# New due times in the order of a GNN and routed-expert kernel: scatters, gathers, sums and attention steps

## The chip, the cores and the metric

The kernel runs on one core of a Trainium2 chip. The metric is the device time of one execution in microseconds. The engines are TensorE (PE, with its weight loads PEld), VectorE (DVE), ScalarE (ACT), GpSimd (POOL) and SyncE (SP, which here issues plain DMAs).

## The reference, cut to what matters

32 graphs of 256 nodes with 128 features (8192 tokens), float32, pass four layers. Every layer has a layer norm in front and is added to x.

```python
# GNN 0
h = silu(rmsnorm((epsilon * x + adj @ x) @ W1 + b1)) ; out = h @ W2 + b2      # 128 -> 512 -> 128
# experts 0: 8 experts, the best 2 for each token, weights by softmax
out = sum_e w[e] * (gelu(x @ W1[e] + b1[e]) @ W2[e] + b2[e])                  # 128 -> 512 -> 128
# GNN 1: attention
Xp = x @ W_a ; A = Xp @ Xp.T ; mag = norm(A, axis=2) ; A = A / (mag * mag.T)
e = where(A >= 0, A, -0.2 * A) ; att = softmax(where(adj > 0, e, -9e15))
out = elu(att @ x + bias)
# experts 1: 16 experts, the best 2; relu; 128 -> 256 -> 128, then
y = x + moe ; out = (y - mean(y)) / sqrt(var(y) + 1e-5) * gamma + beta
```

## The kernel before

One program covers all four layers. x (`xs`) and its normed copy (`kept`) stay in SBUF, each as 64 tiles of 128 tokens.

**Stages.** Layer 0 (`MlpLayer`) goes graph by graph, to about 246 us. The experts' work is cut into chunks of tokens: 20, 20 and 24 tiles for the first expert layer (chunks 0, 1, 2), 20, 20, 12 and 12 for the second (chunks 3 to 6). For each chunk, `Route` works out where each token's two copies go, so that copies for one expert lie together. POOL scatters the rows of `kept` to DRAM with indirect DMAs (`Scatter.pool`, line 1091, the DMA is line 1098; two for each tile). SP loads the sorted rows (`sync_load`, line 949), which waits for all of the chunk's scatters. TensorE goes over them in tiles of 128 (`Experts.tensor`, line 1008): a transposition (line 984), the first matmuls (line 994), the second ones (line 1002). VectorE adds the bias and gives y (line 1079), SP stores y. Chunks have 47, 47, 55, 55, 55, 39 and 39 such tiles. POOL gathers each token's two y from DRAM: four gathers a graph in `Combine.pool_gather` (line 1128, the DMA is line 1140), or in `LastNorm.pool_gather` (line 1617, the DMA is line 1627). VectorE sums them into x: lines 1167 and 1173 (`sum0`, `sum1`), or 1670 and 1675 (`first`, `moe`). The next norm follows: statistics (1179), aggregate (1186), `var_eps` (1192); POOL's power -1/2 for two graphs (`pool_powers`, line 1143, the power is line 1151); ScalarE's norm.

**Attention** (`Attention`) goes graph by graph in three segments: graphs 0 to 9 and 10 to 19, whose softmaxes are done in pairs to save table loads, and 20 to 31, unpaired. They are woven with the tiles of chunks 1, 2 and 3. Steps that are spoken of: the copy of Xp (line 1497), the score times the magnitudes (`score`, line 1509, for which the next graph's transposition at line 1381 waits), the mask (`penalty`, 1504), the row maximum (`masked`, 1518; `neg_max`, 1526), exp on ScalarE (1465), turning e on TensorE (1414), att @ x (1423), `inv_sum` (1530), c_h (`h`, 1539), then the gate's norm (lines 255, 264, 270, 276 on VectorE, 239 on ScalarE) and logits (231, 285). One POOL instruction a step (line 1365) takes the powers of one graph's magnitudes and another's gate variance; TensorE spreads the magnitudes with line 1404.

**Order.** Each engine has one queue and runs it in order. What stands in it is the merge of many streams by due time. A stream is a generator that yields a due time before each step it issues:

```python
def weave(*streams):                       # line 30
    ...
        entry = min(due, key=lambda d: (d[0], d[1]))
        entry[0] = next(entry[2], None)
class Clock:                               # line 42
    def __init__(self, start, *stretches): # (count, each), (count, each)...
    ...
        return self.at[s] + (step - s) * (self.at[s + 1] - self.at[s])
```

The due time of a step is its clock at (graph, tile or scatter number + lag). Due times are plain numbers and no times on the chip; semaphores guard every dependence, so they set the order in each queue and nothing else. The clocks' starts and steps are the constants from line 1747 on (`SCATTER`, `TILES`, `GATHER`, `COMBINE`, `ATTENTION`, `LAST` and so on: start, then the length of a step), the lags are the `lag` tables of the classes. A `POW` is the lag of the powers in a layer. `ATTENTION` has three lengths: first half, second half, tail.

Of the kernel before, what the change touches and what calls it, by code (L numbers as in the profile page):

```python
# [289 lines left out]
class MlpLayer:  # L290
# [4 lines left out]
    lag = dict(load=-1.49, stats=0.04, meanvar=0.06, var_eps=0.49, neg_mean=1.35, xln=1.6, adj_turn=0.86, adjT=0.96,  # L295
               agg=2.01, aggT=2.19, quad=2.83, prod=2.85, hid_ps0=2.39, ss=2.98, sumsq=3.03, x_b2=3.39, hid_ps1=3.35,
               spread=3.05, rms=3.45, hid0=3.64, hid1=3.7, silu0=4.03, silu1=4.05, out=4.49, x=4.74, gate_stats=4.86,
               gate_meanvar=4.88, gate_var_eps=4.98, gate_neg_mean=5.23, gate_xln=5.48, gate_turn=5.73, gate_xT=5.77,
               gate_sum=6.01, logits=6.07)
    POW = 0.37  # L300
# [801 lines left out]
class Combine:  # L1102
# [4 lines left out]
    lag = dict(sum0=0.23, sum1=0.4, stats=0.81, meanvar=1.02, var_eps=1.1, powers=1.13, neg_mean=1.45, xln=1.73)  # L1107
# [124 lines left out]
class Attention:  # L1232
# [4 lines left out]
    lag = dict(adj_load=-0.3, turn=0.37, xT=0.59, xp=0.87, xpT=0.89, A=1.01, squares=1.12, positive=1.34, leaky=1.49,  # L1237
               penalty=1.64, spread=2.14, score=2.16, masked=2.25, neg_max=2.33, exp=2.5, e_turn=2.66, inv_sum=2.69,
               eT=2.93, out=3.51, h=3.53, h_exp=3.74, t=3.9, x=3.97, gate_stats=4.09, gate_meanvar=4.46,
               gate_var_eps=4.48, gate_neg_mean=4.67, gate_xln=4.93, gate_turn=5.16, gate_xT=5.26, gate_sum=5.39,  # L1240
               logits=5.42)
    paired_lag = dict(adj_load=-0.94, turn=0.53, xT=0.54, xp=0.63, xpT=0.64, A=0.83, squares=0.89, positive=0.98,
                      leaky=1.11, penalty=1.23, spread=1.27, score=1.29, masked=1.39, neg_max=1.41, exp=1.54,
                      e_turn=2.61, inv_sum=2.89, eT=2.79, out=3.14, h=3.16, h_exp=4.59, t=4.66, x=4.76,
                      gate_stats=4.78, gate_meanvar=4.9, gate_var_eps=4.91, gate_neg_mean=5.13, gate_xln=5.36,
                      gate_turn=5.55, gate_xT=5.58, gate_sum=5.87, logits=5.89)
    POW = 0.54
    PAIRED_POW = 0.04
    PLACE = dict(mag=0, gate=2)
    DEPTH = 5.5  # L1250
# [314 lines left out]
class LastNorm:  # L1565
# [4 lines left out]
               normed=2.54, scaled=2.81, result=2.83, store=3.11)  # L1570
# [388 lines left out]
```

## Time and profile before

| | us |
|---|---|
| median of 3 runs (lowest to highest) | 1110.51 (1109.72 to 1110.85) |
| profiled execution, device time | 1108.59 |
| its span, first to last instruction | 1106.0 |
| mean granted TensorE clock | 0.946 of full speed |
| busy: PE, PEld | 919.8, 828.6 |
| busy: DVE, ACT, POOL | 692.5, 684.6, 647.0 |

The span is 2.6 us shorter than that execution's device time, and the execution is 1.92 us below the median. In a timeline row the first number is the start in the span, the second the duration, then engine, line, operation and operands; in brackets stands how long the engine sat idle before it and what ended that ("issue": nothing that the profile shows). A matmul row has x and the number of matmuls behind one another. Names in operands: `b_` belongs to the first expert layer, `d_` to the second, `m_` to the sums between the layers, `c_` to the attention, `g_` to the gate, `l_` to the last norm.

### The profile page before, as it was taken

The page shows a single profiled execution, that of the slowest core. Times are in us where ns is not written, and L with a number is a line of the kernel's source. Part 1 is how long each engine was busy: PE and PEld are TensorE (multiplying, and loading weights), DVE is VectorE, ACT ScalarE, POOL GpSimd, SP SyncE. Part 2 cuts the span into 40 slices and gives each one's busy share as a digit, 9 for nine tenths or more (in the row PEclk, how much of TensorE's full clock was granted, in tenths as well). Part 3 has the DMA queues.
Part 4 walks back from the last instruction along what each step waited for, and adds up shares of the span by engine and source line. Part 5 has one row for each costly group of instructions (what it writes and reads, how often), then busy time and mean ns, then how long its engine had stood idle before and what let it go on. Part 6 is the DMA issues. An engine that isn't in the chain of part 4 may idle for free.

```text
span 1106.0 us, 28003 instructions
## 1 busy us (share of the span) xinstructions
PE 919.8 (83%) x6619; PEld 828.6 (75%) x6619; DVE 692.5 (63%) x2848; ACT 684.6 (62%) x2093; POOL 647.0 (58%) x670
## 2 busy tenths in 40 slices
PE   6999999998997999878998887988867877877800
PEld 4999788888997999868888786877757766766600
DVE  4888888874321475456578456689678763266654
ACT  2555655556553577777877775777767764666621
POOL 2332248877777571044542766767866677766673
PEclk9999999999998999989999995999999998999955
DMA  6556244537886885344675633766435775878721
GB/s 185 203 206 223 77 123 132 131 98 224 243 246 184 238 250 160 112 136 135 177 202 150 179 122 89 201 178 180 150 111 157 218 231 175 237 202 230 218 76 51
DMA packets 216252, 189.11 MB, mean 171 GB/s; under 512 B 32289, under 2 KB 184865, under 8 KB 215969
## 3 DMA queue, kind: packets, MB, share of 16 engines
q1 hardware_dynamic: 199712, 153.75, 47.8%
q0 software_dynamic: 16384, 33.59, 10.4%
q8 instruction: 62, 1.02, 0.4%
q14 instruction: 94, 0.76, 0.3%
HBM read 130.82 MB, written 56.43 MB: 169 GB/s over the span
## 4 chain that ended last, share of the span: by engine, by line
PE 49%; issue 18%; POOL 14%; DVE 7%; ACT 6%; DMA 1%; SPq 1%; ACTq 1%; DVEq 1%; POOLq 0%
PE bank L1002 17%; PE bank L994 15%; POOL x_rows L1098 6%; PE bank L476 2%; PE bank L417 2%; POOL l_y L1627 2%; PE bank L984 2%; PE bank L1397 2%; POOL a_powers L397 2%; ACT e_hidT L1058 2%; PE bank L440 1%; POOL c_powers L1365 1%; PE bank L1423 1%; PE bank L231 1%; POOL m_y L1140 1%
## 5 line engine op out<-in xcount | busy, mean ns | idle before, releaser
L994 PE MATMUL bank<-e_xT,e_W 128*128 128x128 f32 x1944 | 282.9, 282 | 13.2 <-ACT e_xT L1042 3.2
L994 PEld LDWEIGHTS bank<-e_xT,e_W 128*128 128x128 f32 x1944 | 252.7, 196 | 19.9 <-issue 9.5
L1058 ACT ACTIVATE e_hidT<-bank,b_b 128x128 f32<-128x128 f32 x596 | 170.8, 373 | 108.5 <-PE bank L994 107.4
L1002 PE MATMUL bank<-b_W,e_hidT 128*128 x1192 | 168.6, 285 | 9.9 <-ACT e_hidT L1058 7.3
L1002 PEld LDWEIGHTS bank<-b_W,e_hidT 128*128 128x128 f32 x1192 | 147.4, 194 | 16.7 <-issue 13.0
L1058 ACT ACTIVATE e_hidT<-bank,d_b 128x128 f32<-128x128 f32 x376 | 118.1, 366 | 64.8 <-PE bank L994 62.5
L1098 POOL DMA_INDIRECT x_rows<-kept,d_slot x128 | 127.8, 998 | 48.1 <-issue 35.3
L1002 PE MATMUL bank<-d_W,e_hidT 128*128 x752 | 131.3, 298 | 27.7 <-issue 14.2
L1627 POOL DMA_INDIRECT l_y<-y_rows,d_slot x128 | 126.0, 984 | 37.3 <-issue 36.1
L1098 POOL DMA_INDIRECT x_rows<-kept,b_slot x128 | 124.5, 973 | 37.4 <-issue 37.0
L1079 DVE TENSOR_TENSOR e_y<-bank,b_b 128x128 f32<-128x128 f32 x149 | 43.3, 291 | 163.1 <-PE bank L1002 159.0
L1002 PEld LDWEIGHTS bank<-d_W,e_hidT 128*128 128x128 f32 x752 | 100.4, 193 | 52.5 <-issue 49.9
L1079 DVE TENSOR_TENSOR e_y<-bank,d_b 128x128 f32<-128x128 f32 x188 | 54.3, 289 | 103.0 <-PE bank L1002 94.7
L397 POOL TENSOR_TENSOR a_powers<-a_squares,neg_half 128x6 f32<-128x6 f32 (+2 forms) x36 | 44.6, 1238 | 120.1 <-DVE a_squares L270 78.5
L984 PE MATMUL bank<-ident,e_x 128*128 128x128 f32 x337 | 94.6, 281 | 12.6 <-DMA e_x<-x_rows 6.2
L1365 POOL TENSOR_TENSOR c_powers<-c_squares,neg_half 128x2 f32<-128x2 f32 (+1 forms) x43 | 37.8, 880 | 92.9 <-DVE c_squares L270 69.8
L1140 POOL DMA_INDIRECT kept<-y_rows,b_slot x64 | 62.4, 976 | 27.6 <-issue 16.9
L1042 ACT COPY e_xT<-bank 128x128 f32<-128x128 f32 x188 | 50.1, 267 | 37.6 <-PE bank L984 34.6
L1140 POOL DMA_INDIRECT m_y<-y_rows,b_slot x64 | 63.0, 984 | 17.8 <-issue 17.6
L417 PE MATMUL bank<-a_aggT,a_W1w 128*128 128x256 f32 x256 | 69.0, 394 | 2.4 <-DVE a_b L183 1.1
L476 PE MATMUL bank<-a_W,a_act_hid 128*128 128x128 f32 x512 | 62.5, 275 | 0.4 <-ACT a_act_hid L489 0.4
L984 PEld LDWEIGHTS bank<-ident,e_x 128*128 128x128 f32 x337 | 49.3, 146 | 15.5 <-issue 7.9
(175 smaller groups left out, 1852.9 us busy)
## 6 DMA issues: line engine op xcount, KB each, us to landing
e_W<-in_L_ffn_W SPq DMA_DIRECT2D x149, 256.0 KB
e_W<-in_L_ffn_w SPq DMA_DIRECT2D x188, 128.0 KB
e_x<-x_rows SPq DMA_DIRECT2D x165, 128.0 KB
y_rows<-e_y SPq DMA_DIRECT2D x165, 128.0 KB
x_rows<-kept SPq DMA_DIRECT2D x22, 512.0 KB, 4.5
a_adj<-in_adj SPq DMA_DIRECT2D x32, 256.0 KB, 2.9
c_adj<-in_adj SPq DMA_DIRECT2D x32, 256.0 KB
xs<-in_x SPq DMA_DIRECT2D x32, 128.0 KB
```

Source lines behind the costliest of these rows:

```text
L397: pool.tensor_tensor(self.powers[:, s % 2, own], self.squares[:, s % 2, own], self.c.neg_half[:, own], ALU.pow).then_inc(self.powers_done, 1)
L417: mm = pe.matmul(self.hid_ps[k][:, 256 * (j % 2):256 * (j % 2) + 256], self.c.a_W1w[:, P * j:P * j + P], self.aggT[:, n % 2], start=True, ...
L476: mm = pe.matmul(self.out_ps[:, P * h:P * h + P], self.act_hid[:, n % 2, 256 * j + P * h:256 * j + P * h + P], c.a_W2[:, j], start=(j == 0 ...
L984: pe.transpose(self.tile_ps[n % 2][:, 0:P], self.x[:, self.row(n)], self.c.ident[:]).then_inc(self.x_turned, 1)
L994: mm = pe.matmul(self.hidT_ps[n % 2][:, P * k:P * k + P], self.W1[:, w, P * k:P * k + P], self.xT[:, n % 2], start=True, stop=True)
L1002: mm = pe.matmul(self.tile_ps[n % 2][:, 256:256 + D], self.hidT[:, n % 2, P * k:P * k + P], layer.W2[:, k * D:][:, bass.ds(column, D)], st ...
L1042: copy(self.xT[:, n % 2], self.tile_ps[n % 2][:, 0:P]).then_inc(self.xT_done, 1)
L1058: op = act.activation(self.hidT[:, n % 2, P * k:P * k + P], self.hidT_ps[n % 2][:, P * k:P * k + P], ACT.Gelu if layer.gelu else ACT.Relu, ...
L1079: dve.tensor_tensor(self.y[:, self.row(n)], self.tile_ps[n % 2][:, 256:256 + D], layer.b2[:, bass.ds(column, D)], ALU.add).then_inc(self.y ...
L1098: pool.indirect_dma_start(chunk.x_dram, bass.IndirectOffsetOnAxis(ap=chunk.layer.slot[:, t, k:k + 1], axis=0), self.kept[:, t], None).then ...
L1140: pool.indirect_dma_start(rows, None, chunk.y_dram, bass.IndirectOffsetOnAxis(ap=self.layer.slot[:, 2 * n + t, k:k + 1], axis=0)).then_inc ...
L1627: pool.indirect_dma_start(self.y[:, n % self.RING, m], None, chunk.y_dram, bass.IndirectOffsetOnAxis(ap=self.layer.slot[:, 2 * n + m // 2, ...
```

## The change

The numbers of the plan change, and nothing else: the starts and step lengths of the clocks, five lag tables (`MlpLayer`, `Combine`, two of `Attention`, `LastNorm`), and the lags of the powers. No instruction, buffer or wait is added or removed.

```diff
@@ -292,12 +292,12 @@
 
 
 
-    lag = dict(load=-1.49, stats=0.04, meanvar=0.06, var_eps=0.49, neg_mean=1.35, xln=1.6, adj_turn=0.86, adjT=0.96,
-               agg=2.01, aggT=2.19, quad=2.83, prod=2.85, hid_ps0=2.39, ss=2.98, sumsq=3.03, x_b2=3.39, hid_ps1=3.35,
-               spread=3.05, rms=3.45, hid0=3.64, hid1=3.7, silu0=4.03, silu1=4.05, out=4.49, x=4.74, gate_stats=4.86,
-               gate_meanvar=4.88, gate_var_eps=4.98, gate_neg_mean=5.23, gate_xln=5.48, gate_turn=5.73, gate_xT=5.77,
-               gate_sum=6.01, logits=6.07)
-    POW = 0.37
+    lag = dict(load=-1.43, stats=0.04, meanvar=0.07, var_eps=0.49, neg_mean=1.34, xln=1.66, adj_turn=0.86, adjT=0.88,
+               agg=2.09, aggT=2.2, quad=2.83, prod=2.85, hid_ps0=2.55, ss=2.97, sumsq=3.03, x_b2=3.57, hid_ps1=3.3,
+               spread=3.05, rms=3.45, hid0=3.64, hid1=3.65, silu0=4.17, silu1=4.19, out=4.55, x=4.82,
+               gate_stats=4.86, gate_meanvar=4.9, gate_var_eps=4.98, gate_neg_mean=5.26, gate_xln=5.48,
+               gate_turn=5.75, gate_xT=5.8, gate_sum=6.05, logits=6.14)
+    POW = 0.3
     POW_OF = dict(x=1, rms=3, gate=5)
     DEPTH = 7
 
@@ -1104,7 +1104,7 @@
 
 
 
-    lag = dict(sum0=0.23, sum1=0.4, stats=0.81, meanvar=1.02, var_eps=1.1, powers=1.13, neg_mean=1.45, xln=1.73)
+    lag = dict(sum0=0.23, sum1=0.48, stats=0.81, meanvar=0.92, var_eps=0.99, powers=1.13, neg_mean=1.38, xln=1.71)
     RING = 4
 
     def __init__(self, sem, sb, c, xs, kept, route, experts, layer):
@@ -1234,18 +1234,18 @@
 
 
 
-    lag = dict(adj_load=-0.3, turn=0.37, xT=0.59, xp=0.87, xpT=0.89, A=1.01, squares=1.12, positive=1.34, leaky=1.49,
-               penalty=1.64, spread=2.14, score=2.16, masked=2.25, neg_max=2.33, exp=2.5, e_turn=2.66, inv_sum=2.69,
-               eT=2.93, out=3.51, h=3.53, h_exp=3.74, t=3.9, x=3.97, gate_stats=4.09, gate_meanvar=4.46,
-               gate_var_eps=4.48, gate_neg_mean=4.67, gate_xln=4.93, gate_turn=5.16, gate_xT=5.26, gate_sum=5.39,
+    lag = dict(adj_load=-0.3, turn=0.36, xT=0.64, xp=0.77, xpT=0.88, A=1.05, squares=1.13, positive=1.38, leaky=1.48,
+               penalty=1.62, spread=2.19, score=2.21, masked=2.25, neg_max=2.36, exp=2.5, e_turn=2.66, inv_sum=2.58,
+               eT=2.89, out=3.5, h=3.53, h_exp=3.74, t=3.9, x=3.97, gate_stats=4.07, gate_meanvar=4.46,
+               gate_var_eps=4.48, gate_neg_mean=4.67, gate_xln=4.93, gate_turn=5.19, gate_xT=5.27, gate_sum=5.39,
                logits=5.42)
-    paired_lag = dict(adj_load=-0.94, turn=0.53, xT=0.54, xp=0.63, xpT=0.64, A=0.83, squares=0.89, positive=0.98,
-                      leaky=1.11, penalty=1.23, spread=1.27, score=1.29, masked=1.39, neg_max=1.41, exp=1.54,
-                      e_turn=2.61, inv_sum=2.89, eT=2.79, out=3.14, h=3.16, h_exp=4.59, t=4.66, x=4.76,
-                      gate_stats=4.78, gate_meanvar=4.9, gate_var_eps=4.91, gate_neg_mean=5.13, gate_xln=5.36,
-                      gate_turn=5.55, gate_xT=5.58, gate_sum=5.87, logits=5.89)
-    POW = 0.54
-    PAIRED_POW = 0.04
+    paired_lag = dict(adj_load=-0.94, turn=0.53, xT=0.54, xp=0.63, xpT=0.64, A=0.83, squares=0.91, positive=0.98,
+                      leaky=1.11, penalty=1.19, spread=1.25, score=1.3, masked=1.39, neg_max=1.42, exp=1.54,
+                      e_turn=2.61, inv_sum=3.0, eT=2.79, out=3.14, h=3.31, h_exp=4.6, t=4.66, x=4.76,
+                      gate_stats=4.78, gate_meanvar=4.9, gate_var_eps=4.92, gate_neg_mean=5.13, gate_xln=5.36,
+                      gate_turn=5.55, gate_xT=5.6, gate_sum=5.87, logits=5.89)
+    POW = 0.55
+    PAIRED_POW = 0.07
     PLACE = dict(mag=0, gate=2)
     DEPTH = 5.5
     NEG_SLOPE = -0.2
@@ -1566,8 +1566,8 @@
 
 
 
-    lag = dict(first=1.27, moe=1.48, stats=1.57, meanvar=1.88, var_eps=1.96, x_beta=0.37, powers=2.31, neg_mean=2.38,
-               normed=2.54, scaled=2.81, result=2.83, store=3.11)
+    lag = dict(first=1.22, moe=1.44, stats=1.63, meanvar=1.89, var_eps=1.97, x_beta=0.5, powers=2.29, neg_mean=2.31,
+               normed=2.55, scaled=2.82, result=2.87, store=3.08)
     RING = 4
 
     def __init__(self, sem, sb, c, w, xs, kept, route, experts, layer, out_dram, B):
@@ -1744,18 +1744,17 @@
 
 
 
-MLP = (-18.3, 7.99, 2.99)
-ROUTE = ((100.1, 2.39), (181.08, 1.99), (256.95, 0.71), (644.55, 1.53), (837.65, 1.1), (947.39, 2.71),
-         (1034.19, 0.92))
-SCATTER = ((164.67, 2.13), (248.42, 1.58), (311.55, 1.49), (684.15, 1.49), (864.05, 1.48), (1030.26, 1.02),
-           (1177.05, 2.1))
-TILES = ((251.35, 1.48), (391.32, 2.94), (548.43, 3.57), (787.24, 2.32), (960.82, 1.79), (1177.94, 1.62),
-         (1243.55, 1.65))
-GATHER = ((400.76, 7.7), (541.26, 10.79), (759.06, 8.86))
-COMBINE = ((415.76, 7.63), (555.23, 13.91), (778.73, 10.47))
-ATTENTION = ((434.54, 15.51, 13.97, 12.09), (621.61, 15.78, 16.32, 11.34), (811.21, 11.56, 13.4, 8.54))
+MLP = (-18.26, 7.99, 2.96)
+ROUTE = ((100.66, 2.39), (180.86, 2.0), (257.08, 0.7), (634.6, 1.54), (827.7, 1.1), (938.54, 2.93), (1023.61, 0.91))
+SCATTER = ((164.67, 2.13), (247.7, 1.64), (301.1, 1.63), (672.67, 1.7), (854.1, 1.46), (1019.81, 0.96),
+           (1097.72, 1.76))
+TILES = ((251.3, 1.48), (381.34, 2.94), (538.53, 3.57), (777.29, 2.32), (950.87, 1.79), (1184.48, 1.62),
+         (1250.09, 1.64))
+GATHER = ((397.81, 8.13), (531.28, 12.84), (749.36, 8.87))
+COMBINE = ((408.43, 7.56), (545.28, 13.91), (768.51, 10.47))
+ATTENTION = ((424.58, 15.51, 13.97, 12.09), (611.71, 15.78, 16.32, 11.34), (801.26, 11.56, 13.4, 8.54))
 WEIGHTS = 262.0
-LAST = ((947.26, 8.07), (1208.74, 6.48), (1274.96, 6.67), (1314.98, 5.8))
+LAST = ((937.31, 8.07), (1215.28, 6.48), (1281.17, 6.7), (1321.37, 5.96))
 
 
 class Plan:
```

In words, for the clocks: everything from `TILES[1]` to `TILES[4]`, with `GATHER[1:]`, `COMBINE[1:]`, `ATTENTION` and `LAST[0]`, starts about 10 sooner; `TILES[5:]` and `LAST[1:]` start 6.5 later; chunk 6's scatters start 79 sooner (1177.05 to 1097.72) with shorter steps, behind those of chunk 5 and without the former gap.

## Rows read from the trace of the kernel before

**Rows 1.** The page, part 1: busy us, share, instructions of each engine

```profile
PE 919.8 (83%) x6619; PEld 828.6 (75%) x6619; DVE 692.5 (63%) x2848; ACT 684.6 (62%) x2093; POOL 647.0 (58%) x670
```

**Rows 2.** Table of waits: engine, line, releaser: us in all, times, longest

```profile
PE bank L1381 <- DVE c_score L1509: 7.1, 8, 1.8
```

**Rows 3.** Windows: length, busy of PE, PEld, DVE, ACT, POOL; clock, DMA, GB/s

```profile
630.00:642.00 12.00, 8.52 (x73) 7.86 (x72) 4.51 (x18) 8.82 (x26) 9.33 (x11) 1.00 0.53 159
662.00:666.40 4.40, 1.81 (x15) 1.36 (x14) 3.27 (x12) 3.73 (x9) 0.64 (x1) 1.00 0.49 142
666.40:694.00 27.60, 23.23 (x90) 19.17 (x89) 16.60 (x68) 13.92 (x45) 19.89 (x21) 0.51 0.29 83
```

**Rows 4.** Timeline of POOL: start, us, line, operation, idle before and releaser

```profile
633.25 0.96 POOL L1098 DMA_INDIRECT x_rows<-kept,d_slot  x1 [0.30 <-issue]
634.24 1.04 POOL L1365 TENSOR_TENSOR c_powers<-c_squares,neg_half 128x4 f32<-128x4 f32 x1
```

**Rows 5.** Timeline of VectorE, then of TensorE, 629 to 641 us

```profile
629.86 0.17 DVE L270 TENSOR_SCALAR c_squares<-g_meanvar 128x2 f32<-128x2 f32 x1
...
635.31 0.16 DVE L276 SCALAR_TENSOR_TENSOR g_neg_mean<-g_meanvar,c_powers 128x2 f32<-128x2 f32 x1 [2.54 <-POOL c_powers L1365]
...
635.33 0.43 PE L1404 MATMUL bank<-ident,c_powers 128*128 128x128 f32 x2 [1.26 <-POOL c_powers L1365]
...
640.58 0.66 PE L1414 MATMUL bank<-ident,c_e 128*128 128x128 f32 x4 [2.20 <-ACT c_e L1465]
```

**Rows 6.** Timeline of VectorE, then of TensorE, 673 to 675 us

```profile
673.27 0.61 DVE L1539 SCALAR_TENSOR_TENSOR c_h<-bank,c_inv_sum,c_bias 128x128 f32<-128x128 f32 x2 [0.25 <-PE bank L1423]
...
674.18 0.67 DVE L1509 TENSOR_TENSOR c_score<-c_score,bank 128x512 f32<-128x512 f32 x1
...
674.99 0.66 PE L1381 MATMUL bank<-ident,kept 128*128 128x128 f32 x2 [1.33 <-DVE c_score L1509]
```

**Rows 7.** Timeline of ScalarE at 750 us

```profile
750.14 0.60 ACT L1465 ACTIVATE c_e<-c_score,c_neg_max,c_powers 128x256 f32<-128x256 f32 x1 [1.58 <-DVE c_neg_max L1526]
```

**Rows 8.** Timeline of POOL, then of VectorE, 373 to 402 us

```profile
373.89 0.95 POOL L1140 DMA_INDIRECT kept<-y_rows,b_slot  x1 [0.30 <-issue]
381.64 1.04 POOL L1151 TENSOR_TENSOR m_rstd<-m_var_eps,neg_half 128x4 f32<-128x4 f32 x1 [6.80 <-DVE m_var_eps L1192]
...
390.50 0.96 POOL L1140 DMA_INDIRECT m_y<-y_rows,b_slot  x1 [0.30 <-issue]
...
395.00 0.73 POOL L1365 TENSOR_TENSOR c_powers<-c_squares,neg_half 128x2 f32<-128x2 f32 x1
...
399.13 0.60 DVE L1167 SCALAR_TENSOR_TENSOR xs<-kept,b_weight,xs 128x128 f32<-128x128 f32 x2
399.69 0.29 DVE L1079 TENSOR_TENSOR e_y<-bank,b_b 128x128 f32<-128x128 f32 x1
...
401.81 0.29 DVE L1079 TENSOR_TENSOR e_y<-bank,b_b 128x128 f32<-128x128 f32 x1 [0.22 <-PE bank L1002]
```

**Rows 9.** Timeline of POOL and VectorE, behind the last chunk's tiles

```profile
1060.70 0.95 POOL L1627 DMA_INDIRECT l_y<-y_rows,d_slot  x1 [0.30 <-issue]
...
1063.34 0.61 DVE L1670 SCALAR_TENSOR_TENSOR kept<-l_y,d_weight,kept 128x128 f32<-128x128 f32 x2 [3.04 <-DMA l_y<-y_rows,d_slot]
```

**Rows 10.** Line 1140: count, shortest, median, longest ns, first and last start

```profile
L1140 POOL DMA_INDIRECT m_y<-y_rows,b_slot x64: 940/953/1260, 355.1 to 748.6; - x64
```

**Rows 11.** Timeline of POOL, VectorE and SP's DMA queue, 965 to 987 us

```profile
965.21 0.99 POOL L1098 DMA_INDIRECT x_rows<-kept,d_slot  x1 [0.30 <-issue]
...
965.53 0.60 DVE L1670 SCALAR_TENSOR_TENSOR kept<-l_y,d_weight,kept 128x128 f32<-128x128 f32 x2
...
986.96 1.98 SPq L958 DMA_DIRECT2D e_x<-x_rows  x4
```

**Rows 12.** Timeline of SP's DMA queue and of TensorE, 236 to 243 us

```profile
236.91 1.90 SPq L958 DMA_DIRECT2D e_x<-x_rows  x4
...
242.73 0.30 PE L984 MATMUL bank<-ident,e_x 128*128 128x128 f32 x1 [0.85 <-issue]
```

## The prediction

> **What bounds the kernel now.** I read the busy table first: TensorE works 919.8 of 1106.0 us [rows 1], so every microsecond to be had is one of the 186 in which it stands still. Whatever a reordering does to the other engines counts only where one of those idle times ends on a moved step. The table of waits then says which releasers these are; the one that the change touches most is VectorE's masked score, for which TensorE waited 8 times, 7.1 us in all [rows 2]. Third, windows around the hand-over from the tiles of chunk 2 to those of chunk 3 show the clock: from 666.4 to 694 TensorE was granted 0.51 (1.2 of 2.4 GHz), after 4.4 us in which it had worked only 1.81; between 630 and 642, where it worked 8.52 of 12 us, it was granted 1.00 [rows 3]. Last I read the timeline of each engine at the places where the sorted due times differ.
>
> **What the change is.** No instruction is added or removed. Each engine's queue is its streams merged by due time, so only neighbours change places: sorting the old and the new due times gives 53 of 655 steps on POOL, 3 of some 820 on SP, 14 of 940 on TensorE, about 40 of 890 on ScalarE and 270 of 2000 on VectorE at another place. Most of the numbers do nothing: all of what follows tile stretch 1 is due 9.95 sooner, together, across an empty stretch of due times (328 to 381), and the last two expert chunks and their sums 6.5 later, together. ScalarE changes between exp, gelu and silu as often as before, so its table loads stay.
>
> **The gain that I count on** is on POOL at 634 us. The power of the second segment's step 6 (line 1365; it serves graph 15's magnitudes and graph 11's gate) ran at 634.24, straight behind two scatters of chunk 3, of 1.26 us each [rows 4], though its input stood at 630.0 (0.17 us from 629.86). Behind it waited VectorE 2.54 us for g_neg_mean, and TensorE 1.26 us for the spread of graph 15; ScalarE's norm and its exp with a table load follow, and TensorE waits 2.20 for that [rows 5]. With the new numbers the power stands two scatters earlier, at 631.7. TensorE's own wait of 1.26 goes entirely (it reached that point at 634.07), and the later wait of 2.20 keeps its length, since its whole chain moves along. Bounds: 0 (VectorE's or ScalarE's own work fills the gap) and 2.5 (both scatters). I take 1.26, the idle time of the row. The scatters lose nothing: chunk 3's loads wait for the last y of chunk 2, 6 us behind the last scatter.
>
> **The paired segments' c_h** (line 1539) moves behind the mask and the score (line 1509). At 673.27 VectorE did the two c_h, 0.61 us, then c_adj and the score, for which TensorE waited 1.33 us [rows 6]. The score is then 0.5 sooner, and what needs c_h (the gate's turn, right behind) 0.6 later, so I count 0.4 of the 0.6. Of the eight waits in rows 2 two have this form and nothing behind them that swallows it (the other, 1.35 us, at 483 us): 0.8. Bounds 0 and 1.2. At 665 and 608 the same move only lengthens the next wait, for exp.
>
> **Small things against it.** In the unpaired segment neg_max of graph 22 stands behind an aggregate (about 0.2) and a tile's e_y (0.3): exp, which already waited 1.58 for it, is 0.5 later [rows 7], and 0.2 more once behind a tile of chunk 3. I charge 0.7, bounds 0 and 1.2. inv_sum and some route steps leave full stretches of VectorE: 0.2 gained, bounds 0 and 0.7.
>
> **Third-chunk gathers and sums, and the first chunk's.** For the first chunk, the norm's power (line 1151), which waited 6.80 us for VectorE, now stands ahead of three gathers that had used this gap (the last at 373.89). They go behind it. Its own input is also one tile later (2.12 us between the e_y of two tiles), so it runs at about 383.4 and the gathers at 384.6 to 387.1. The same happens at the next power, so the fourth gather of graph 5 goes from 390.50 to about 398.9, and the attention's first power from 395.00 to about 396.7. VectorE wants that gather at 399.13 now, and behind one more tile and the neg_max, at 401.4 to 401.7, in the new order [rows 8]. A gather starts at 1060.70 and VectorE goes on at 1063.34, 2.64 later [rows 9]: 401.5. So it lands just in time; the first spread may be 0.3 late. I take 0.1, bounds 0 and 4.2 (below). The middle and third chunks' gathers come up to 13 us later as well and still lie ahead of their sums, and the powers there waited for inputs: 0.
>
> What would break this is a slower gather. The 128 gathers of line 1140 took at most 1.26 us each, beside all that VectorE did between 354 and 748 us (the row is that of half of them) [rows 10]. The Trainium skill, page "SBUF — State Buffer", section "SBUF: two separate sides", has a rule against this change: while VectorE runs certain two-port operations GpSimd can't write descriptors, and a 620 ns transfer takes 3100. By it three gathers moved in among VectorE's sums would be late by up to 3 x 2.5 = 7.5 us, and the sum would be about +6. The rows speak against it; the sum goes by them.
>
> **The last two chunks' scatters in one row.** Chunk 6's last eight scatters were mixed with gathers of graphs 10 to 12, the last at 965.21. Now they all come first, so graph 10's gathers are later by up to 8 x 1.27 = 10.2 us, its last one at about 956 and landed at 959. VectorE used it at 965.53: 6 us to spare. The scatters end sooner, yet their rows are loaded only at 986.96, where SP had waited for chunk 5's y [rows 11]. Both ends covered: 0, bounds 0 and 1 (a queue that is equally long at 966 comes out the same). Chunk 0's last scatter trades places with one of chunk 1 and the first load, at 236.91, is 1.27 later; TensorE turned that tile at 242.73, after 0.85 of issue and no wait for data [rows 12]. Taken 0, bounds 0 and 0.4.
>
> **Sum:** -1.26 - 0.8 + 0.7 - 0.2 + 0.1 = -1.5 us. Against the profiled execution, 1108.59, that is 1107.1; this one lies 1.92 below the median of the runs shown, so I say 1110.5 - 1.5 = 1109.0. With every bound at its good end -4.4, and with every small one at its bad end and no gain at 634 it is +2.6. About 0.2%, 2.2 us, is what a measurement of this kernel can tell from no change.
>
> **Rivals.** *More waits than I saw move* (faster). Eight waits for the score, with up to 0.61 to be had at each, are 4.9, of which I counted 0.8. Half of the rest is 2.0: -3.5, 1107.0. For it: 270 steps move on VectorE. Against: in five of eight another wait follows at once.
> *The clock* (faster). In 666.4 to 694 TensorE worked 23.2 us at half clock; at full clock it would be 11.6. VectorE, ScalarE and POOL work 16.6, 13.9 and 19.9 us there, partly in turn with it, so about half comes through: -5.8 with the -1.5, 1103.2. It needs TensorE's clock not to fall at 666, or to rise sooner, through the 0.5 us less idle. Against: the idle time before it is hardly touched.
> *All hidden*: the power at 634 only brings other waits forward, and the exchanges cancel: 0, 1110.5.
> *Gathers late* (slower). One mechanism, at VectorE's sum of graph 5, 401.5 us, and again two graphs on. VectorE goes in order, so a sum that waits holds up the next tile's e_y and copy, and through them TensorE. If the power that POOL waits for comes one tile later than I put it, or gathers land that much later, each sum waits 2.1 us: +4.2 - 1.5 = +2.7, 1113.2. It decides when the landing is over 0.3 us later than 401.5. For it: there is no slack left in my arithmetic, and 1063 us, where I read the 2.64, is a quiet stretch. The skill's rule above would work here too.
> *A new fall of the clock* (slower), as at 666 but short, from a gap that is now longer, or a start order that costs more: +2.5 and more, 1113.
>
> **Numbers.** Forecast case 0.42 (0.10 of it over 2.2 us faster, 0.32 within), more waits 0.16, clock 0.08, hidden 0.13, gathers late 0.14, new fall 0.07. So faster 0.34, same 0.45, slower 0.21. The range goes from just above the clock's case to a little over the gathers' case: 1103.8 to 1113.8.
>
> **What would show it.** Right: the power of that step 6 starts two scatters earlier and TensorE has no wait of 1.26 for c_powers there; waits for the score fall from 7.1 to about 6; the scatters stand in one row near 942 to 951, with no wait of VectorE for l_y behind; POOL's wait of 6.80 becomes about 12, with the three gathers behind it. Wrong: VectorE waiting for a DMA at line 1167 near 401; TensorE waiting there on e_xT; low-clock stretches at other places than at 666.

## The result, and the profile after

The changed kernel took 1105.05 us in the median of 20 runs (1095.96 to 1112.89), the kernel before 1110.36 in 20 runs beside them (1103.75 to 1115.33). The ratio is 0.9942, with a 95% interval of 0.9924 to 0.9960: 6.4 us faster, by 4.4 to 8.4 (the two medians differ by 5.3). One of the 20 runs, 1112.89, counts as a slow one. I had said 1.5 us, within what can be told from nothing.

The first surprise is the spread. Runs of one kernel differ by 12 to 17 us, and the one profiled execution of the changed kernel (1107.92 us, span 1106.2) is no shorter than that of before (span 1106.0). Two rows of its page, the busy table and the granted clock by 40 slices of the span:

```profile
PE 925.3 (84%) x6619; PEld 835.3 (76%) x6619; DVE 692.3 (63%) x2848; ACT 683.8 (62%) x2093; POOL 649.1 (59%) x670
...
PEclk9999999999998999989999995999899998999965
```

The mean clock was 0.938 here and 0.946 there. Measured by 1 us windows, TensorE was at half clock for 89 us ahead of its last matmul, in the profile of before for 68. TensorE's idle time up to the last tile fell from 134.4 to 128.9 us. At half clock TensorE is busy longer and idle less, so a part of that fall is the clock's: run 3 below, with the old order behind layer 0 and 85 us at half clock, has 131.5. So the two traces can't be subtracted as wholes: a gain in waits is there, and the lower clock of this execution ate it. What can be compared is a single wait, or a stretch in which both clocks are alike. The waits of the changed kernel, of several groups in order (engine, line, releaser: us in all, times, longest):

```profile
PE bank L1414 <- ACT c_e L1465: 18.0, 10, 2.6
PE bank L1397 <- DVE c_xpT L1497: 12.4, 13, 2.6
DVE g_neg_mean L276 <- POOL c_powers L1365: 8.3, 11, 2.1
PE bank L1381 <- DVE c_score L1509: 6.9, 9, 1.2
DVE xs L1167 <- DMA m_y<-y_rows,b_slot: 4.7, 4, 1.8
PE bank L1423 <- DVE logits L285: 4.0, 10, 0.6
PE bank L222 <- DVE c_h L1539: 1.0, 1, 1.0
PE bank L1404 <- POOL c_powers L1365: 0.5, 1, 0.5
```

Before, the waits for exp were 16.7 us, for the powers 2.4 (TensorE) and 15.3 (VectorE, line 276), for the copy of Xp 14.0, for the logits 5.7, for the score 7.1 [rows 2]; VectorE never waited for a gather at line 1167.

**At 634 us** the power (line 1365) now runs at 631.27, right behind its input, and neither it nor the norm's power at 612 waits; POOL's timeline, then TensorE's:

```profile
612.36 1.04 POOL L1151 TENSOR_TENSOR m_rstd<-m_var_eps,neg_half 128x4 f32<-128x4 f32 x1
...
631.27 1.04 POOL L1365 TENSOR_TENSOR c_powers<-c_squares,neg_half 128x4 f32<-128x4 f32 x1
...
633.56 0.38 PE L1404 MATMUL bank<-ident,c_powers 128*128 128x128 f32 x2
...
638.75 1.11 PE L1414 MATMUL bank<-ident,c_e 128*128 128x128 f32 x4 [2.48 <-ACT c_e L1465]
```

TensorE's spread at 633.56 has no idle time, where it had 1.26 [rows 5]; the wait for exp grew from 2.20 to 2.48. **At 400 us** the timelines of POOL, VectorE and TensorE show the loss:

```profile
380.63 1.07 POOL L1151 TENSOR_TENSOR m_rstd<-m_var_eps,neg_half 128x4 f32<-128x4 f32 x1 [12.13 <-DVE m_var_eps L1192]
381.90 1.01 POOL L1140 DMA_INDIRECT kept<-y_rows,b_slot  x1 [0.19 <-issue]
...
396.18 0.94 POOL L1140 DMA_INDIRECT m_y<-y_rows,b_slot  x1 [0.30 <-issue]
...
400.65 0.61 DVE L1167 SCALAR_TENSOR_TENSOR xs<-kept,b_weight,xs 128x128 f32<-128x128 f32 x2 [1.78 <-DMA m_y<-y_rows,b_slot]
...
401.93 1.15 PE L1002 MATMUL bank<-b_W,e_hidT 128*128 x8 [1.03 <-DVE e_xT L1042]
```

POOL's wait for the norm's power grew from 6.80 to 12.13 us, the gathers went behind it, and graph 5's last one (396.18) let VectorE go on only at 400.65, 4.47 later, while my row had said 2.64 [rows 9]. VectorE waited 1.78 us, TensorE 1.03 behind it. **The c_h exchange**, TensorE's timeline at 675 and 685:

```profile
674.81 0.66 PE L1381 MATMUL bank<-ident,kept 128*128 128x128 f32 x2 [0.87 <-DVE c_score L1509]
...
685.33 0.69 PE L222 MATMUL bank<-ident,kept 128*128 128x128 f32 x2 [0.97 <-DVE c_h L1539]
```

The wait for the score is 0.87 where it was 1.33 [rows 6], but ten microseconds on stands a wait for c_h that did not exist. **The scatters in one row**, POOL, VectorE and SP's queue near 951 to 987:

```profile
950.62 0.96 POOL L1098 DMA_INDIRECT x_rows<-kept,d_slot  x1 [0.30 <-issue]
951.89 0.98 POOL L1627 DMA_INDIRECT l_y<-y_rows,d_slot  x1 [0.30 <-issue]
...
963.42 0.61 DVE L1670 SCALAR_TENSOR_TENSOR kept<-l_y,d_weight,kept 128x128 f32<-128x128 f32 x2
...
986.53 2.00 SPq L958 DMA_DIRECT2D e_x<-x_rows  x4
```

The last scatter starts at 950.62 instead of 965.21, VectorE takes graph 10's gathers at 963.42 without waiting, and chunk 6's loads start at 986.53 instead of 986.96 [rows 11]: nothing gained, nothing lost. Behind the last tiles VectorE has one wait more for a gather (1.35 us at 1070), which costs nothing: from the last tile's y to the end it is 52 us in both. **Layer 0**, on which I had said nothing, windows around the route step of chunk 0 (columns as in [rows 3]), and with it the long stretch at half clock behind 666, which is as it was [rows 3]:

```profile
115.00:132.00 17.00, 15.50 (x102) 13.23 (x101) 13.79 (x56) 10.78 (x22) 5.47 (x6) 1.00 0.33 91
665.50:693.00 27.50, 23.29 (x86) 18.88 (x87) 16.17 (x66) 14.69 (x48) 20.29 (x21) 0.51 0.31 83
```

### The profile page after: what moved, and what is told of

Same layout as the page of the kernel before. It is cut to its first block, busy times and chain, and to the rows that moved or that the text cites. A ratio compares the mean times of both kernels' runs of the same rounds, so it can differ in the third digit from the quotient of the medians.

```text
span 1106.2 us, 28004 instructions
## 1 busy us (share of the span) xinstructions
PE 925.3 (84%) x6619; PEld 835.3 (76%) x6619; DVE 692.3 (63%) x2848; ACT 683.8 (62%) x2093; POOL 649.1 (59%) x670
## 3 DMA queue, kind: packets, MB, share of 16 engines
q8 instruction: 63, 1.03, 0.4%
## 4 chain that ended last, share of the span: by engine, by line
PE 57%; issue 15%; POOL 11%; DVE 6%; ACT 5%; DMA 2%; SPq 1%; ACTq 1%; DVEq 0%; POOLq 0%
PE bank L1002 19%; PE bank L994 17%; POOL x_rows L1098 4%; PE bank L1397 3%; PE bank L984 3%; PE bank L476 3%; PE bank L417 2%; POOL l_y L1627 2%; POOL a_powers L397 2%; PE bank L1423 2%; PE bank L231 2%; ACT e_hidT L1058 2%; PE bank L440 1%; PE bank L1414 1%; POOL c_powers L1365 1%
## 5 line engine op out<-in xcount | busy, mean ns | idle before, releaser
L994 PE MATMUL bank<-e_xT,e_W 128*128 128x128 f32 x1944 | 286.9, 285 | 13.1 <-ACT e_xT L1042 3.5
L994 PEld LDWEIGHTS bank<-e_xT,e_W 128*128 128x128 f32 x1944 | 257.4, 199 | 19.8 <-issue 9.3
L1627 POOL DMA_INDIRECT l_y<-y_rows,d_slot x128 | 126.6, 989 | 37.3 <-issue 36.7
L397 POOL TENSOR_TENSOR a_powers<-a_squares,neg_half 128x6 f32<-128x6 f32 (+2 forms) x36 | 44.5, 1236 | 117.4 <-DVE a_squares L270 84.6
L1140 POOL DMA_INDIRECT kept<-y_rows,b_slot x64 | 63.5, 992 | 28.6 <-issue 16.7
```

What stands on the lines that cost most here:

```text
L397: pool.tensor_tensor(self.powers[:, s % 2, own], self.squares[:, s % 2, own], self.c.neg_half[:, own], ALU.pow).then_inc(self.powers_done, 1)
L994: mm = pe.matmul(self.hidT_ps[n % 2][:, P * k:P * k + P], self.W1[:, w, P * k:P * k + P], self.xT[:, n % 2], start=True, stop=True)
L1140: pool.indirect_dma_start(rows, None, chunk.y_dram, bass.IndirectOffsetOnAxis(ap=self.layer.slot[:, 2 * n + t, k:k + 1], axis=0)).then_inc ...
L1627: pool.indirect_dma_start(self.y[:, n % self.RING, m], None, chunk.y_dram, bass.IndirectOffsetOnAxis(ap=self.layer.slot[:, 2 * n + m // 2, ...
```

## The experiments

Every run has the kernel before beside it on the same chip. "At equal clock" is a fit over 252 runs of this study: span against the time at half clock, 2 x (1 - mean clock) x span, one slope for all and one offset for each kernel. The slope is 0.24 us of span for each us at half clock, the scatter about it 2.2 us, and each offset has an error of about 0.7 us. The kernel before itself comes out 1.4 us lower on the chip of runs 1 to 4 than on the two others, so take an offset as good to about 1. The changed kernel comes out 4.9 faster than before at equal clock, so its gain was not luck with the clock.

A place is given as chunk.tile: "tiles 1.12 to 1.24" goes from tile 12 to tile 24 of chunk 1, each at the start of its y on VectorE (line 1079).

**1. The attention's tables alone.** The kernel before, with

```diff
- lag, paired_lag, POW = 0.54, PAIRED_POW = 0.04      # Attention, before
+ lag, paired_lag, POW = 0.55, PAIRED_POW = 0.07      # as in the change
```

> The kernel before with the changed lags of the attention alone (both tables and both POW); all clocks as before. Theory A (the gain lies in the orders inside the attention's steps, on VectorE and ScalarE): most of the 5 to 6 us, 0.9945 to 0.996. Theory B (the gain lies in where POOL's powers stand against scatters and gathers, which the clocks set): 0.999 to 1.001, and VectorE's wait for POOL's powers at line 276 stays near 15 us. By my prediction's terms: -0.8 for c_h, +0.7 for neg_max, so 0.9999.

Measured: 0.9956 (0.9935 to 0.9977); at equal clock -3.0. VectorE's wait at line 276 stayed at 15.3 us, and TensorE's waits for the powers went from 2.4 to 3.0. A part of the gain is in the attention's own order.

**2. The clocks alone** (all but the MLP's).

```diff
- ROUTE, SCATTER, TILES, GATHER, COMBINE, ATTENTION, LAST   # before
+ the same as in the change
```

> The kernel before with all changed starts and steps of the clocks except the MLP layer's; all lags as before. Theory A: -1.3 us or less, 0.998 to 1.000. Theory B: most of the gain, 0.994 to 0.997, and VectorE's wait for POOL's powers at line 276 falls from 15.3 to about 8 us as in the changed kernel.

Measured: 0.9987 (0.9963 to 1.0012); at equal clock 0.0. So neither theory A nor theory B holds alone. The spread behind the power at 634 lost its wait and the gathers at 400 got theirs (1.77 us); VectorE's wait at line 276 fell from 15.3 to 12.4 us and not to 8.

**3. The MLP layer alone.**

```diff
- lag, POW = 0.37;  MLP = (-18.3, 7.99, 2.99);   ROUTE = ((100.1, 2.39), (181.08, 1.99), (256.95, 0.71), ...
+ lag, POW = 0.3;   MLP = (-18.26, 7.99, 2.96);  ROUTE = ((100.66, 2.39), (180.86, 2.0), (257.08, 0.7), ...
```

> The kernel before with the changed lags, POW and clock of the MLP layer and the first three route clocks alone. The changed kernel's profile reaches the first expert tile 2.2 us sooner, of which 1.9 came at 127 us, where the profile of before shows a low clock and this one does not. Theory of the clock (that difference belongs to the execution, not to the kernel): 0.999 to 1.001. Theory M (layer 0 is really faster): 0.998, -2.2 us, and no low clock near 127 us here either.

Measured: 0.9973 (0.9952 to 0.9993). I had expected nothing, and was wrong. The traces of all fourteen kernels settle it, by the time from graph 12's to graph 31's squares (line 585 on VectorE):

| kernels | 12 to 31, us |
|---|---|
| layer 0's lags of before, low clock at 127 (before, 1, 2, 5) | 137.92, 137.97, 137.95, 138.94 |
| the same lags, no low clock there (6, 7, 9, 10, 12) | 136.31, 136.26, 136.26, 136.32, 136.26 |
| the changed lags (changed kernel, 3, 4, 8, 11) | 135.77, 135.80, 135.76, 135.79, 135.74 |

The order is worth 0.5 us by itself. One wait that it shortens is TensorE's for the route's counts (line 746), 1.30 before; the changed kernel's timeline of TensorE:

```profile
126.68 0.24 PE L746 MATMUL bank<-r_taken,before 128*128 128x160 bf16 x1 [1.09 <-DVE r_count L823]
```

With the shorter idle time none of five executions had the low clock there; with the longer one (1.30 to 1.42 us) four of nine had, and lost 1.6 us or more by it. Five against nine is too few to call that shown.

**4. The changed kernel with the first chunk's gathers and sums put back.**

```diff
- GATHER = ((397.81, 8.13), ...    COMBINE = ((408.43, 7.56), ...
+ GATHER = ((390.81, 7.7), ...     COMBINE = ((405.81, 7.63), ...
```

> The changed kernel with the first chunk's gathers and sums back where they were against the tiles. The changed kernel's profile shows VectorE waiting 4.7 us for gathers near 387, 400, 413 and 429 and TensorE 1.3 us more behind it. If these waits cost what TensorE shows, this is 1.3 us faster than the changed kernel: 0.993 against 0.9942; if something else covers them, the same 0.994. Between the expert layers' tiles 1.12 and 1.24 it should take 26.8 us and not 28.35.

Measured: 0.9929 (0.9900 to 0.9957), at equal clock 2.9 faster than the changed kernel. No wait of VectorE for a gather is left at line 1167, and tiles 1.12 to 1.24 take 26.87 us.

**5 and 6. The attention's two tables, one at a time.** 5 has paired_lag and PAIRED_POW of the change, 6 has lag and POW.

```diff
- paired_lag(... penalty=1.23, score=1.29, inv_sum=2.89, h=3.16 ...)   # 5
+ paired_lag(... penalty=1.19, score=1.3,  inv_sum=3.0,  h=3.31 ...)
- lag(... xT=0.59, xp=0.87, A=1.01, spread=2.14, score=2.16, neg_max=2.33, inv_sum=2.69 ...)   # 6
+ lag(... xT=0.64, xp=0.77, A=1.05, spread=2.19, score=2.21, neg_max=2.36, inv_sum=2.58 ...)
```

> The kernel before with the changed table of the paired attention segments (graphs 0 to 19) and PAIRED_POW alone. With all of the attention's tables it was 0.9956. If the paired part carries that gain (TensorE's waits for the score 3.13 to 2.15 us between tiles 2.54 and 3.24): 0.997 to 0.998, and these waits fall to about 2.1. If the unpaired part carries it: 0.999 to 1.001. By my prediction's term for c_h: -0.8 us, 0.9993.

> The kernel before with the changed table of the unpaired segment (graphs 20 to 31) and POW alone. My prediction charged +0.7 us here for the later neg_max: 1.0006. If instead the unpaired part carries the attention's gain: 0.997 to 0.998, with TensorE's waits for the copy of Xp (line 1497) between tiles 3.24 and 4.0 down from 9.0 to 7.5 us. The waits for the score there should go up from 2.0 to 3.3.

Measured: 5 is 0.9987 (0.9962 to 1.0012), 6 is 0.9984 (0.9958 to 1.0009). Neither is told from no change. At equal clock 5 is 0.8 slower and 6 is 0.9 faster than before, together -0.1 against -3.0 for both tables in run 1: with errors of about 1 each that is either noise or two halves that help each other, and no run here tells which. My +0.7 for the unpaired table is not borne out. The waits of run 6, whole span:

```profile
PE bank L1397 <- DVE c_xpT L1497: 13.1, 13, 2.5
PE bank L1381 <- DVE c_score L1509: 8.5, 10, 1.8
PE bank L984 <- DVE e_y L1079: 4.8, 6, 1.8
```

The score went up (7.1 to 8.5), as I had said, and the copy of Xp (14.0 to 13.1), the logits (5.7 to 4.6) and e_y (5.3 to 4.8) went down by more.

**7. The clocks without the first chunk's gathers and sums.**

```diff
  the change's clocks as in 2, but
- GATHER = ((397.81, 8.13), ...    COMBINE = ((408.43, 7.56), ...
+ GATHER = ((390.81, 7.7), ...     COMBINE = ((405.81, 7.63), ...
```

> The changed clocks as in the run of the clocks alone (0.9987), but the first chunk's gathers and sums back where they were against the tiles. The theory that late gathers cost 1.5 us: 1.5 us faster than that run, 0.997 to 0.9975, and 26.8 us instead of 28.4 between tiles 1.12 and 1.24. The rival (the wait of VectorE is made up for later): 0.9987 again.

Measured: 0.9962 (0.9941 to 0.9983), and 26.71 us between tiles 1.12 and 1.24, against 28.38 in run 2. Late gathers cost 1.5 to 1.7 us there. The whole differs by 2.8 us here (1.4 and 4.2 faster than before) and by 1.5 between the changed kernel and run 4 (6.4 and 7.9), with errors as large as that.

This run shows one thing more. Its tables are those of before, the norm's too, and it had full clock from tile 2.36 to 2.48, the stretch with the power of my main term. TensorE's two spreads there:

```profile
625.13 0.43 PE L1404 MATMUL bank<-ident,c_powers 128*128 128x128 f32 x2 [0.58 <-POOL c_powers L1365]
...
638.79 0.43 PE L1404 MATMUL bank<-ident,c_powers 128*128 128x128 f32 x2
```

In the kernel before, where the first of the two is

```profile
620.40 0.43 PE L1404 MATMUL bank<-ident,c_powers 128*128 128x128 f32 x2 [0.59 <-POOL c_powers L1365]
```

the second waits 1.26 [rows 5]. Here it does not wait, the first keeps its 0.58, and the stretch takes 39.69 us instead of 40.85: 1.16 less, close to the 1.26 that I had priced. Run 2 has the same two waits (0.59 and none).

**8. Run 4 with c_h back in front of the score.**

```diff
- paired_lag = dict(... out=3.14, h=3.31, ...
+ paired_lag = dict(... out=3.14, h=3.16, ...
```

> The changed kernel with the first chunk's gathers and sums back (0.9929), and c_h (the lag h of the paired table) back in front of the mask and the score. If the exchange of c_h and the score gains what I said, 0.4 us at each of two places, this is 0.8 slower than that: 0.9936. If what it takes from the waits for the score (3.1 to 2.1 us between tiles 2.54 and 3.24) comes back as the new wait for c_h at line 222 (1.0 us), the two are equal: 0.993, with both waits as before the change.

Measured: 0.9903 (0.9865 to 0.9940, 6 runs), not slower than 0.9929. Waits of run 4, and below them of run 8:

```profile
PE bank L222 <- DVE c_h L1539: 1.0, 1, 1.0
PE bank L1381 <- DVE c_score L1509: 6.7, 9, 1.2
```

```profile
PE bank L1397 <- DVE c_xpT L1497: 12.3, 13, 2.6
PE bank L1381 <- DVE c_score L1509: 8.4, 9, 1.7
PE bank L984 <- DVE e_y L1079: 3.2, 3, 1.7
```

The 1.0 for c_h is gone and 1.7 are back at the score. The exchange gained nothing that a run can tell.

**9. The two norms' tables alone.**

```diff
- Combine.lag(sum1=0.4,  meanvar=1.02, var_eps=1.1 ...)   LastNorm.lag(first=1.27, moe=1.48 ...)
+ Combine.lag(sum1=0.48, meanvar=0.92, var_eps=0.99 ...)  LastNorm.lag(first=1.22, moe=1.44 ...)
```

> The kernel before with the changed lag tables of the two norms behind the sums (Combine and LastNorm) alone, the only part that no run so far has had by itself. My prediction gave it no term, so 1.000. The parts measured so far (MLP layer 0.9973, attention 0.9956, clocks 0.9987) already give 0.9917 together against 0.9942 for all; if they are not to be doubted, this is slower, 1.001 to 1.003, otherwise the same.

Measured: 0.9981 (0.9955 to 1.0008), at equal clock -1.7: rather faster than slower. See run 10.

**10. Only POOL's order around the power at 634.**

```diff
- SCATTER = (... (684.15, 1.49), ...   PAIRED_POW = 0.04
+ SCATTER = (... (682.6, 1.7), ...     PAIRED_POW = 0.07
```

> The kernel before with chunk 3's scatters placed against the powers as in the changed kernel, and PAIRED_POW 0.07: only POOL's order moves. My prediction's main term: -1.26 us, 0.9989, with TensorE's wait for POOL's powers (line 1404) between tiles 2.36 and 2.48 down from 1.85 to about 0.6 us. With the tables of the two traces, where that stretch is 2.3 us shorter at equal clock in the version with everything: -2.3 us, 0.998, and the wait gone. If the wait only moves to the exp behind it (line 1414): 1.000.

Measured: 0.9991 (0.9971 to 1.0012). POOL's timeline with the norm's power (line 1151) and two of the attention's, then TensorE's spreads behind them:

```profile
618.18 1.20 POOL L1151 TENSOR_TENSOR m_rstd<-m_var_eps,neg_half 128x4 f32<-128x4 f32 x1 [5.52 <-DVE m_var_eps L1192]
...
624.42 1.04 POOL L1365 TENSOR_TENSOR c_powers<-c_squares,neg_half 128x4 f32<-128x4 f32 x1
...
636.82 1.04 POOL L1365 TENSOR_TENSOR c_powers<-c_squares,neg_half 128x4 f32<-128x4 f32 x1
...
625.52 0.43 PE L1404 MATMUL bank<-ident,c_powers 128*128 128x128 f32 x2 [1.84 <-POOL c_powers L1365]
...
639.03 0.38 PE L1404 MATMUL bank<-ident,c_powers 128*128 128x128 f32 x2
```

The wait of 1.26 is gone (639.03 has none), but the step before it now waits 1.84 where it had waited 0.59: the sum is 1.84, as before (1.85). POOL stood 5.52 us for the norm's var_eps, and then came four scatters ahead of that earlier power, where there had been three. The fourth is there through PAIRED_POW: with 0.04, as in runs 2 and 7, the power is due just ahead of it, with 0.07 just behind, and that costs the first spread 1.25. Run 9, whose var_eps comes earlier, shows the other half, POOL then TensorE:

```profile
608.05 1.04 POOL L1151 TENSOR_TENSOR m_rstd<-m_var_eps,neg_half 128x4 f32<-128x4 f32 x1
...
614.68 1.04 POOL L1365 TENSOR_TENSOR c_powers<-c_squares,neg_half 128x4 f32<-128x4 f32 x1 [1.84 <-DVE c_squares L270]
...
616.16 0.38 PE L1404 MATMUL bank<-ident,c_powers 128*128 128x128 f32 x2
...
630.98 0.43 PE L1404 MATMUL bank<-ident,c_powers 128*128 128x128 f32 x2 [1.19 <-POOL c_powers L1365]
```

Here the norm's power does not wait, so the earlier of the two spreads has no wait, and the later one keeps 1.19. So the clocks alone take 1.26 (runs 2 and 7), the norm's var_eps takes the 0.59, and only both parts together take the whole 1.85. Between tiles 3.12 and 3.24 run 9 was 1.0 slower than before (25.3 against 24.3); why is open.

**11. Run 8 with the unpaired score as before.**

```diff
- lag(... spread=2.19, score=2.21, masked=2.25, neg_max=2.36 ...)
+ lag(... spread=2.14, score=2.16, masked=2.25, neg_max=2.33 ...)
```

> The changed kernel with the first chunk's gathers and the paired c_h put back (0.9903), and now also spread, score and neg_max of the unpaired table as before. The later score raised TensorE's waits for it (line 1381) between tiles 3.24 and 4.0 from 2.0 to 3.4 us. If that is a loss by itself, this is 1.3 us faster, 0.989, with these waits at 2.0 and the ones for the copy of Xp still 7.8. If the later score is what shortened the waits for the copy of Xp and the logits, they go back up and this is no faster: 0.990 or more.

Measured: 0.9929 (0.9905 to 0.9953), no faster; at equal clock 3.2 slower than run 8, with an error of 1.1. The waits:

```profile
PE bank L1397 <- DVE c_xpT L1497: 12.8, 13, 2.6
PE bank L1381 <- DVE c_score L1509: 6.9, 7, 1.7
PE bank L984 <- DVE e_y L1079: 4.8, 5, 1.9
```

The score's fell by 1.5 from run 8, and those for e_y (3.2 to 4.8) and the copy of Xp (12.3 to 12.8) rose by 2.1. Between tiles 3.24 and 4.0, where the step moved, the wait for e_y rose (2.6 to 4.2) and a little that for the logits (2.9 to 3.3); the one for the copy of Xp stayed at 7.9, so the later score is not what shortened that one.

**12. The scatters of the last two chunks in one row, alone.**

```diff
- ROUTE[5:], SCATTER[5:] = (947.39, 2.71), (1034.19, 0.92); (1030.26, 1.02), (1177.05, 2.1)
+ ROUTE[5:], SCATTER[5:] = (948.47, 2.93), (1033.54, 0.91); (1029.74, 0.96), (1107.65, 1.76)
```

> The kernel before with the last two chunks' scatters in one row, as in the changed kernel (with the clocks of their two routes), and nothing else. My prediction: no effect, 1.000, the eight scatters end near 952 and no wait of VectorE for the gathers of graph 10. Rival: graph 10's gathers, 10 us later, hold VectorE and TensorE up near 958: 1.001 to 1.003. Second rival: scatters that end 13 us sooner let chunk 6 start sooner: under 0.999.

Measured: 0.9985 (0.9962 to 1.0008), at equal clock +0.7: no effect to be told. The last scatter, the first gather, and VectorE's use of graph 10:

```profile
957.78 0.96 POOL L1098 DMA_INDIRECT x_rows<-kept,d_slot  x1 [0.30 <-issue]
959.05 0.98 POOL L1627 DMA_INDIRECT l_y<-y_rows,d_slot  x1 [0.30 <-issue]
...
971.21 0.60 DVE L1670 SCALAR_TENSOR_TENSOR kept<-l_y,d_weight,kept 128x128 f32<-128x128 f32 x2
```

## Why the prediction was right in its range and too small in its forecast

The sign was right and the measured time lies in the range, but the forecast of -1.5 was a quarter of what came, and the case that I held likeliest, under 0.2%, did not happen. Of the rivals "more waits than I saw move" (0.16) comes nearest in time, with -3.5, but its reason did not come: the waits for the score hardly fell (7.1 to 6.9), others did. And the low end of my range, 1103.8, came from the rival with the clock, which did not come either. So that the time lies inside is in part luck. By stretches in which both kernels had full clock, or nearly:

| stretch | order of before | changed order | measured in |
|---|---|---|---|
| layer 0, graphs 12 to 31 | 136.3 | 135.8 | all traces |
| tiles 1.12 to 1.24 | 26.8 | 28.35 | changed, 2; put back: 4, 7 |
| tiles 2.12 to 2.24 | 31.8 | 31.2 | changed, 4, 8, 11 |
| tiles 2.36 to 2.48 | 40.85 | 38.6 | 8, 11 (c_h as before) |
| tiles 3.12 to 3.24 | 24.3 | 23.3 | changed, 4 |

That is -0.5 + 1.5 - 0.6 - 2.3 - 1.0 = -2.9. The -2.3 is from kernels with c_h put back. With the whole change there is only the comparison at equal time at half clock: 40.75 us in the changed kernel against 42.2 to 42.5 in 3, 6 and 12 (3.4 us at half clock each), and 42.4 in run 4 against 44.5 in 1 and 5 (6.8 each), so -1.4 to -2.1. The stretch 3.12 to 3.24 is also shorter in runs 1, 5, 6 and 10 (22.8 to 23.5), so no single table owns it.

The rest lies between tiles 3.24 and 4.54. The changed kernel took 188.9 us for it, with 17.1 at half clock. Runs 3 and 12, with the old order there and as much at half clock, took 189.8 and 190.4; run 4 took 184.9, against 188.1 in run 6, both with 10.2. So I put 1 to 3 us there, an estimate from these pairs. With it the sum is -3 to -6, and the measured 4.9 at equal clock lies inside. Which waits make up this part is open: TensorE's idle time fell from 40.2 to 36.2 us, but in run 3 it is 37.3 with the old order, so most of that fall is the clock's.

- **Powers before scatters, -1.26.** Right in place, mechanism and size: the wait went, and run 7, with the clocks alone, took 1.16 off that stretch. What I missed is beside it. The stretch gained more in the whole change (1.4 to 2.3), since the wait of 0.59 at the spread before went too; that hangs on the norm's var_eps, in a table that I had passed over. I looked at the power's own two scatters and not at what POOL had waited for before them. Run 10 shows the risk in that: with the new PAIRED_POW and without the norm's table, one scatter more between the norm's power and the next one eats the whole gain.
- **c_h behind the score, -0.8.** Wrong. The wait for the score fell (3.1 to 2.1 us between tiles 2.54 and 3.24) and came back as 1.0 to 1.5 for c_h at line 222. I had counted 0.4 of the 0.6 as gained, because what needs c_h comes later; it took all of it, and run 8, with c_h put back, has the old waits again.
- **Unpaired segment, +0.7.** Not borne out: run 6 is 0.9 faster at equal clock, though its interval still allows 0.7 slower. The step that failed is the later exp: TensorE's waits for exp behind tile 3.24 are 0.72 us before and 0.79 after. In the changed kernel, between tiles 3.24 and 4.0, waits for the score rose from 2.0 to 3.4 us, and those for the copy of Xp, the logits and e_y, all work of VectorE, fell by 1.1, 1.7 and 1.3. Run 11 ties the fall for e_y to the later score; the one for the copy of Xp has another cause that no run isolates. I priced one moved step by itself; what goes back in a full VectorE queue lets something else forward, and I had only counted one side.
- **Layer 0, nothing.** Missed: 0.5 us, and perhaps a fall of the clock.
- **First chunk's gathers, +0.1.** The rival "gathers late" came true beside the gain, at its very place, VectorE's sum of graph 5, and for its second reason. POOL and VectorE were on time: the stage began 2.7 us sooner, so 398.9 in my clock was 396.2. The landing took 4.47 us and not 2.64, read behind the last tiles: the DMA engines were 0.77 busy here (396 to 401 us) and 0.31 there (1053 to 1064). Neither value is a stray one: VectorE's three longest waits behind the last tiles end 2.4 to 2.7 us after their gather in all fourteen traces, and two near 400 and 413 end 4.3 to 4.5 after theirs, in the changed kernel and in run 2. I had put 2.1 us for each of two sums in the rival, 4.2 in all; VectorE waited 1.78 and 1.71 there, and TensorE lost 1.5. So the bound held, the value of 0.1 was 1.4 too small. The mechanism of the Trainium skill's page "SBUF — State Buffer" (section "SBUF: two separate sides") would hold the gathers on POOL itself; line 1140's in the changed kernel between 380 and 410 took 0.94 to 1.12. The trace does not bear that one out for these gathers: POOL was not held, the data came late.
- **Scatters in one row, 0.** Right, also in run 12.
- **The clock.** The long stretch at half clock behind 666 is in the changed kernel too, so that rival did not come. That three runs lay within 1.1 us had made me think the time steady; over all its runs the kernel before goes from 1103.75 to 1116.90.

What stays open: the parts measured alone (3, 1, 2, 9; the first three route clocks are in both 2 and 3) multiply to 0.9897, against 0.9942 for all together. Their errors, added as squares, make about 0.0046. At equal clock the gap is smaller: -1.9, -3.0, 0.0 and -1.7 are -6.6 together, with an error of 1.3, against -4.9. So this is most likely noise, and a wait that two parts both gain can't be excluded. And none of the single parts but 1, 3 and 7 is told from no change by itself.

A version that is probably faster than both is the changed kernel with the first chunk's gathers where they were: 0.9929, 0.9903 and 0.9929 in runs 4, 8 and 11, against 0.9942. The traces show why in each (26.9 to 27.1 us between tiles 1.12 and 1.24); the intervals alone would not tell it from the changed kernel.

## What to carry to other kernels

When a queue's order changes, follow each moved step back to what its engine last waited for, not only to its neighbours: run 10 removed one wait and lengthened the one before it by as much, while runs 2 and 7 removed the same wait at no cost, with one scatter less in between. On a full in-order engine price the exchange, never the one step: what moves back lets something forward, and my errors on c_h and on neg_max were both one-sided. Take a DMA's landing time from a stretch as busy as the one in question; 2.64 or 4.47 us was the difference between a gather just in time and 1.5 us lost.

## What the runs showed of the hardware

A single execution says little about half a per cent here. TensorE's clock falls to half for short stretches in every one of the fourteen traces. Some places are common to all (near 349 and 926 us, and the long stretch behind 666, of 17 to 27 us), others are not: the fall at 127 us came in four of nine traces with the same lags of layer 0. Over the 20 runs of the changed kernel the time at half clock lies between 112 and 160 us, and over all 252 runs the span follows it with 0.24 us per us. The first 28 us of layer 0 add their own scatter: graph 1's squares came between 24.3 and 28.6 us, also in kernels whose layer 0 is the same. Indirect gathers landed later in the busier of two stretches: 2.4 to 2.7 us after their start behind the last tiles (0.31 busy), 4.3 to 4.5 near 400 us (0.77 busy). Waits, on the other hand, mostly repeat to 0.1 us from kernel to kernel where the order and the clock are the same (the two for the powers 1.85, 1.84, 1.81 and 1.86 us in the kernel before and in 3, 6 and 12; tiles 1.12 to 1.24 take 26.71 to 26.88 us in eight kernels and 27.09 to 27.27 in the four others whose gathers are early), so they tell far finer than the time does. They do not always: in 2, 8 and 12, the three whose long stretch at half clock is 17 us and not 24 to 27, TensorE waits 0.9 to 1.3 us for a power between 662 and 678 us, and in no other trace. Which of the two brings the other is open.
